# Layer-norm scale from Ln and Exp on ScalarE with a Newton step on VectorE, in a one-core language-model block

## Chip, cores and metric

One core of one Trainium2 chip. The metric is the device time of one execution in microseconds; the kernel before has a median of 913.18 us over 3 runs (912.86 to 915.55).

## What is computed

The input is 32 x 128 token ids. A bracket level (0 to 31) is found for each token by a clipped running sum, and the level's embedding is the first hidden row. Then follow a state-space block with residual and layer norm, and a mixture of experts, each fed by a layer norm. Cut to what matters:

```python
def _layernorm(x, eps=1e-05):
    m = jnp.mean(x, -1, keepdims=True); v = jnp.var(x, -1, keepdims=True)
    return (x - m) / jnp.sqrt(v + eps)

h = level_emb[levels] * 0.15                       # only 32 different rows
# state-space block on _layernorm(h): selective scan over 128 steps, 256 channels x 16 states
pre = scan_out @ w_out.T + b_out + _layernorm(h)
h = h + (pre - mu) * rsqrt(var + 1e-5) * gamma + beta         # norm 1
# 8 experts, top 2, capacity 1280 each, on _layernorm(h)      # norm 2
h = h + moe(_layernorm(h))
```

## The kernel before

Because the first hidden row depends on the level alone, a **prologue** works on a table of 32 levels (in 4 copies on 128 partitions): it normalises that table (line 1030 to 1039), projects it, and builds tables of decays and inputs per level. Then **8 chunks** of 512 tokens follow. In each, 16 steps expand the tables for the chunk's tokens by one-hot products on PE (`expand_ac` into the decay bank, `expand_b` into two scan banks used in turn); ACT turns decays into exponents (`decay_a`, line 874) and copies the C part (`copy_ca`, line 885); DVE scans (line 1232); POOL multiplies by C (lines 726 and 750; DVE takes three of 16 at line 1238); PE sums the states (line 1719). What ends a chunk runs inside the next two chunks' steps: the out projection and norm 1 (statistics, line 1269 variance, root on ACT at line 913, reciprocal on DVE at line 1292, application at line 1300), then norm 2 (variance again at line 1269, root at line 916, reciprocal at line 1313, the small product with the mean at line 1316, application on ACT at line 923), then routing of tokens to experts (lines 1328 to 1406), whose rows POOL scatters to memory. Last come the **expert tiles** (from about 504 us beside the last norms, alone from about 600 us): products on PE (lines 1800 to 1826), Gelu on ACT (line 945), Tanh for the gates (line 935).

The order is written out by hand. Each engine has a list of steps `q` from 0 to 31 per chunk, and constants say at which step a piece of the previous chunks' end stands: on ACT norm 1's root at step 20 and norm 2's at step 31 (`A_STD1`, `A_STD2`), on DVE norm 1's reciprocal at step 22 (`S_H - 1`) and norm 2's at step 0 of the chunk after (`S_NORM2`). Within an engine the order is fixed; between engines semaphores wait. An engine runs its list strictly in turn, so a late operation holds back all behind it. ScalarE's function tables are loaded by instructions that the program does not write; they stand in the trace as ACT_TABLE_LOAD with the line of the operation that needed them. On DVE, `link` is "signal, then wait for it", which makes the next operation wait for this one.

Of the kernel before, what the change touches and what calls it, by code (L numbers as in the profile page):

```python
# [24 lines left out]
COPIES = 4 * LEVELS  # L25
# [35 lines left out]
def program(nc, x_tok, level_emb, w_inT, b_in, w_dtT, b_dt, a_log, w_BT, b_B, w_CT, b_C, d_skip,  # L61
            w_outT, b_out, gamma, beta, router_wT, w1, w2, out):
    f32, bf16, f16, i32 = mybir.dt.float32, mybir.dt.bfloat16, mybir.dt.float16, mybir.dt.int32
    ALU, ACT, AX = mybir.AluOpType, mybir.ActivationFunctionType, mybir.AxisListType

    ctx = ExitStack()
    with ctx:
# [6 lines left out]
        def sem(name):  # L74
            return ctx.enter_context(nc.semaphore(name))
# [148 lines left out]
        nrm = sb("nrm", [P, 4, TILES])  # L224
# [22 lines left out]
        def tmp(parts, *dims):  # L247
# [24 lines left out]
        dbc = pro2[0:COPIES, 3168:3168 + NP]  # L272
# [3 lines left out]
        emb, h0, x0 = [  # L276
            weights[:, 0:4 * WSEC].bitcast(f32)[0:COPIES, k * HID:(k + 1) * HID] for k in range(13, 16)]
# [98 lines left out]
        def count_bank(cp):  # L376
# [8 lines left out]
        rows_init = sem("rows_init")  # L385
        vstep = sem("vstep")
        lev_out, lev_back = sem("lev_out"), sem("lev_back")
        p_var, p_std, p_x0, p_x0T, p_x0Ts, p_xs, p_x, p_z, p_xsT, p_xsTs, p_dbc, p_abs, p_exp = [
            sem(f"p_{k}") for k in ("var", "std", "x0", "x0T", "x0Ts", "xs", "x", "z", "xsT", "xsTs", "dbc", "abs", "exp")]
        p_zc, p_ez, p_eA, p_dtx, p_shift, p_before, p_hot, onehot_ready = [  # L390
            sem(f"p_{k}") for k in ("zc", "ez", "eA", "dtx", "shift", "before", "hot", "onehot")]
        ident_ready = sem("ident_ready")
# [4 lines left out]
        a_ready, a_copied, ca_ready, ca_copied = sem("a_ready"), sem("a_copied"), sem("ca_ready"), sem("ca_copied")  # L397
        b_ready, scan_done, sum_done, v_done = sem("b_ready"), sem("scan_done"), sem("sum_done"), sem("v_done")
        even_v, even_p, odd_p = sem("even_v"), sem("even_p"), sem("odd_p")
        pre_ready, hb_ready, var1, std1, t1_ready, h_ready = [  # L400
            sem(k) for k in ("pre_ready", "hb_ready", "var1", "std1", "t1_ready", "h_ready")]
        var2, std2, nrm2, x2_ready, hi_ready, logit_taken = [
            sem(k) for k in ("var2", "std2", "nrm2", "x2_ready", "hi_ready", "logit_taken")]
        hot_ready, cnt_taken, route_done, h_stored = [
            sem(k) for k in ("hot_ready", "cnt_taken", "route_done", "h_stored")]
        scattered = [sem(f"scattered{k}") for k in range(2)]
# [402 lines left out]
        def _(act):  # L809
            A = nc.scalar.activation  # L810

            act.wait_ge(p_var, 1)
            A(nrm[0:COPIES, 1, 0:1], nrm[0:COPIES, 0, 0:1], ACT.Sqrt).then_inc(p_std, 1)
            act.wait_ge(p_abs, 1)
            A(tmps[1], tmps[0], ACT.Exp, scale=-1.0).then_inc(p_exp, 1)
            act.wait_ge(ld_a, 16)
# [93 lines left out]
            def end_op(cp, q):  # L910
                if q == A_STD1:
                    act.wait_ge(var1, cp + 1)
                    A(nrm[:, 1, :], nrm[:, 0, :], ACT.Sqrt).then_inc(std1, 1)
                if q == A_STD2:
                    act.wait_ge(var2, cp + 1)
                    A(nrm[:, 1, :], nrm[:, 0, :], ACT.Sqrt).then_inc(std2, 1)
                if q == A_NORM2:
                    act.wait_ge(nrm2, cp + 1)

                    act.wait_ge(h_stored, 16 * (cp + 1))  # L920
                if q in (A_NORM2, A_NORM2 + 1):
                    for j in range(2 * (q - A_NORM2), 2 * (q - A_NORM2) + 2):
                        A(rows4[:, j, :], rows4[:, j, :], ACT.Identity, bias=nrm[:, 3, j:j + 1],
                          scale=nrm[:, 2, j:j + 1]).then_inc(x2_ready, 1)
                if q == A_HIGH:
                    act.wait_ge(x2_ready, TILES * cp + TILES)

                    wait(act, scattered[cp % 2], 16 * 2 * TILES * (cp // 2))
                    A(x_hi[cp % 2], rows4[:, :, :], ACT.Copy, scale=X_UP).then_inc(hi_ready, 1)
# [83 lines left out]
        def _(dve):  # L1013
            v = nc.vector
            n = [0]

            def done(ins):
                ins.then_inc(vstep, 1)
                n[0] += 1

            def after():
                dve.wait_ge(vstep, n[0])

            def link(ins):
                done(ins)
                after()


            dve.wait_ge(ld_emb, 64)
            link(v.tensor_scalar(h0[:, :], emb[:, :], TOK_SCALE, None, ALU.mult))  # L1030
# [4 lines left out]
            dve.wait_ge(ld_tok, 16)  # L1035
            link(v.tensor_copy(x_f, x_int))
            dve.wait_ge(p_std, 1)
            link(v.reciprocal(nrm[0:COPIES, 2, 0:1], nrm[0:COPIES, 1, 0:1]))
            v.tensor_scalar(x0[:, :], h0[:, :], mv[0:COPIES, 0, 0:1], nrm[0:COPIES, 2, 0:1], ALU.subtract,
                            ALU.mult).then_inc(p_x0, 1)  # L1040
            link(v.tensor_scalar(acc[0], x_f, 40.0, None, ALU.is_equal))
# [229 lines left out]
            def end_op(cp, q):  # L1271
                for j in range(TILES):
                    if q == S_STATS1[j]:

                        dve.wait_ge(pre_ready, TILES * cp + 2 * (j // 2) + 2)
                        stats(pre[:, j * HID:(j + 1) * HID], j)
                if q == S_GAMMA:
                    aggregate()
                if q in (S_GAMMA, S_GAMMA + 1):

                    if q == S_GAMMA:
                        if cp:
                            dve.wait_ge(a_ready, a_at["T", cp - 1, 1] + 1)
                        after()
                    for j in range(2 * (q - S_GAMMA), 2 * (q - S_GAMMA) + 2):
                        v.scalar_tensor_tensor(rows4[:, j, :], pre[:, j * HID:(j + 1) * HID], mv[:, j, 0:1],
                                               gamma_b[:, :], ALU.subtract, ALU.mult).then_inc(t1_ready, 1)
                    if q == S_GAMMA:
                        variance(var1)
                if q == S_H - 1:  # L1290
                    dve.wait_ge(std1, cp + 1)
                    done(v.reciprocal(nrm[:, 2, :], nrm[:, 1, :]))
                if q in (S_H, S_H + 1):

                    if q == S_H:
                        after()
                        dve.wait_ge(t1_ready, TILES * cp + TILES)
                        dve.wait_ge(hb_ready, cp + 1)
                    for j in range(2 * (q - S_H), 2 * (q - S_H) + 2):
                        v.scalar_tensor_tensor(rows4[:, j, :], rows4[:, j, :], nrm[:, 2, j:j + 1],  # L1300
                                               pre[:, j * HID:(j + 1) * HID], ALU.mult, ALU.add).then_inc(h_ready, 1)
                if q in (S_STATS2, S_STATS2 + 1):
                    if q == S_STATS2:
                        dve.wait_ge(h_ready, TILES * cp + TILES)
                    for j in range(2 * (q - S_STATS2), 2 * (q - S_STATS2) + 2):
                        stats(rows4[:, j, :], j)
                if q == S_STATS2 + 2:
                    aggregate()
                    variance(var2)
                if q == S_NORM2:  # L1310

                    dve.wait_ge(std2, cp + 1)
                    done(v.reciprocal(nrm[:, 2, :], nrm[:, 1, :]))
                if q == S_NORM2 + 1:
                    after()
                    v.scalar_tensor_tensor(nrm[:, 3, :], mv[:, :, 0], -1.0, nrm[:, 2, :], ALU.mult,
                                           ALU.mult).then_inc(nrm2, 1)
                if q == S_LOW:
                    dve.wait_ge(hi_ready, cp + 1)
                    v.scalar_tensor_tensor(x_lo[cp % 2], rows4[:, :, :], X_UP, x_hi[cp % 2], ALU.mult, ALU.subtract)  # L1320
# [614 lines left out]
```

## Time and profile before

| | before |
|---|---|
| median of 3 runs | 913.18 us |
| the profiled execution | 919.17 us, span 917.4 us |
| busy in it: PE, DVE, ACT, POOL | 708.5, 591.2, 472.4, 499.8 us |
| mean granted TensorE clock | 0.862 |

The profiled execution's own time is 0.65% above the median. Busy time is an average over the stages: DVE leads in the chunks, PE in the expert tiles.

### The profile page before, as it was taken

To read this page: it belongs to the slowest core of one execution; us is meant where nothing else is said; L and a number is where in the kernel's file an instruction comes from. 1 tells how busy PE (TensorE), PEld (TensorE's weight loads), DVE (VectorE), ACT (ScalarE), POOL (GpSimd) and SP (SyncE) were. 2 spreads that over 40 slices of the span, in tenths; PEclk is the share of its full clock that TensorE was granted. 3 is DMA by queue.
4 is the path that set the end of the run, shared out by engine and by line. 5 is a ranking of instruction groups with operands and counts; after the bars stand their busy time and mean duration, and the time that the engine had idled before them with its cause. 6 is when DMAs were issued, how large, how long until landed. Compare 5 with 4: busy or idle time off the path is not lost.

```text
span 917.4 us, 17822 instructions
## 1 busy us (share of the span) xinstructions
PE 708.5 (77%) x5348; PEld 455.5 (50%) x5349; DVE 591.2 (64%) x1148; ACT 472.4 (51%) x791; POOL 499.8 (54%) x428
## 2 busy tenths in 40 slices
PE   3143688776868669587785778799999999999992
PEld 1011132232413324133241556688888888888882
DVE  5999979788696886968879263665543333333330
ACT  3243345655456464554643817367755555555550
POOL 3377788766968878787796306342222323222222
PEclk9995677787877777768797888989999999999997
DMA  6999501001121121211202113355532333232322
GB/s 209 298 297 297 143 24 57 26 12 58 48 64 42 36 76 41 64 43 35 64 24 62 47 58 86 91 144 146 152 61 48 48 49 52 47 52 47 47 23 23
DMA packets 63984, 74.30 MB, mean 81 GB/s; under 512 B 5895, under 2 KB 57646, under 8 KB 63664
## 3 DMA queue, kind: packets, MB, share of 16 engines
q1 hardware_dynamic: 51632, 57.90, 21.9%
q0 software_dynamic: 12288, 15.58, 10.1%
q8 instruction: 36, 0.59, 0.3%
q14 instruction: 28, 0.23, 0.1%
HBM read 31.44 MB, written 43.52 MB: 82 GB/s over the span
## 4 chain that ended last, share of the span: by engine, by line
PE 58%; DVE 14%; ACT 9%; issue 6%; POOL 0%; DMA 0%; POOLq 0%; ACTq 0%; DVEq 0%
PE bank L1800 6%; PE bank L1802 6%; PE bank L1801 6%; PE ybank L1719 6%; DVE weights L1232 4%; PE pre L1732 4%; PE pre L1824 3%; PE pre L1826 3%; PE pre L1825 3%; PE ybank L1824 3%; PE ybank L1825 3%; PE ybank L1826 3%; PE bank L1661 2%; ACT arena L874 2%; PE bank L1700 2%
## 5 line engine op out<-in xcount | busy, mean ns | idle before, releaser
L772 POOL DMA_INDIRECT out<-arena x64 | 102.8, 1607 | 226.8 <-DVE arena L1531 197.4
L750 POOL TENSOR_TENSOR weights<-weights,arena 128x512 f32<-128x512 f32 x128 | 184.8, 1445 | 45.5 <-DVE weights L1238 30.2
L1800 PE MATMUL bank<-arena,weights 128*128 128x256 f16 x512 | 141.9, 277 | 14.9 <-issue 7.3
L945 ACT ACTIVATE arena<-bank 128x512 f32<-128x512 f32 x128 | 76.4, 597 | 131.9 <-PE bank L1802 126.9
L1512 DVE SCALAR_TENSOR_TENSOR arena<-arena 128x512 f16<-128x512 f32 x128 | 87.4, 690 | 85.6 <-ACT arena L949 85.3
L1801 PE MATMUL bank<-arena,weights 128*128 128x256 f16 x512 | 141.3, 276 | 0.0
L1802 PE MATMUL bank<-arena,weights 128*128 128x256 f16 x512 | 140.9, 275 | 0.0
L874 ACT ACTIVATE arena<-bank 128x504 f32<-128x504 f32 x100 | 59.4, 594 | 128.4 <-PE bank L1661 125.4
L1661 PE MATMUL bank<-arena 64*128 64x256 f16 x256 | 61.1, 328 | 54.3 <-DVE arena L1155 15.2
L1719 PE MATMUL ybank<-weights,sel 128*32 128x512 f32 x512 | 98.7, 857 | 0.0
L726 POOL TENSOR_TENSOR weights<-weights,arena 128x504 f32<-128x504 f32 x55 | 70.7, 1285 | 49.1 <-DVE weights L1232 47.3
L1232 DVE TENSOR_TENSOR_SCAN weights<-arena,bank 128x512 f32<-128x512 f32 x58 | 70.1, 1209 | 35.5 <-issue 18.2
L949 ACT ACTIVATE arena<-arena 128x512 f16<-128x512 f32 x128 | 80.6, 630 | 5.0
L1824 PE MATMUL ybank<-weights,arena 128*128 x256 | 70.4, 275 | 0.0
L1826 PE MATMUL ybank<-weights,arena 128*128 x256 | 70.4, 275 | 0.0
L1825 PE MATMUL ybank<-weights,arena 128*128 x256 | 70.3, 275 | 0.0
L1824 PE MATMUL pre<-weights,arena 128*128 x256 | 69.8, 273 | 0.0
L1825 PE MATMUL pre<-weights,arena 128*128 x256 | 69.8, 273 | 0.0
L1826 PE MATMUL pre<-weights,arena 128*128 x256 | 69.8, 273 | 0.0
L1700 PE MATMUL misc<-arena 96*128 96x256 f16 x128 | 40.2, 331 | 29.8 <-DVE weights L1232 29.7
L1800 PEld LDWEIGHTS bank<-arena,weights 128*128 x512 | 50.2, 98 | 24.2 <-issue 16.7
L1662 PE MATMUL bank<-arena 64*128 64x256 f16 x256 | 61.9, 329 | 0.0
(285 smaller groups left out, 1602.3 us busy)
## 6 DMA issues: line engine op xcount, KB each, us to landing
dispatch_rows<-weights SPq DMA_DIRECT2D x18, 1192.5 KB, 16.3
arena<-in_w SPq DMA_DIRECT2D x64, 256.0 KB, 3.3
arena<-dispatch_rows SPq DMA_DIRECT2D x33, 265.0 KB, 2.9
out<-rows SPq DMA_DIRECT2D x8, 512.0 KB, 3.2
weights<-in_a_log SPq DMA_DIRECT2D x1, 2048.0 KB, 10.5
weights<-level_scratch SPq DMA_DIRECT2D x1, 1024.0 KB, 5.6
out<-arena POOLq DMA_INDIRECT x64, 3.8
weights<-in_w_inT SPq DMA_DIRECT2D x2, 256.0 KB, 2.9
```

The costliest lines, as they stand in the source:

```text
L750: g.tensor_tensor(pair, pair, c_sb[c % 2].unsqueeze(1).to_broadcast([P, 2, PAIRS]), ALU.mult).then_inc(odd_p, 1)
L772: g.indirect_dma_start(out=out, out_offset=bass.IndirectOffsetOnAxis(tok_i[s][:, k:k + 1], 0), in_=y_sb[s][:, k, :], in_offset=None, compu ...
L949: A(h_hi[s][:, 2 * b:2 * b + 2, :], g_sb[b].rearrange("p (j t) -> p j t", j=2), ACT.Copy, scale=H_UP).then_inc(f_hi, 1)
L1232: v.tensor_tensor_scan(odd_part(n_), aslot(n_), item_bank("B", n_, 0)[:, :], 0.0, ALU.mult, ALU.add).then_inc(scan_done, 1)
L1512: v.scalar_tensor_tensor(h_lo[s][:, 2 * b:2 * b + 2, :], g_sb[b].rearrange(pair, j=2), H_UP, h_hi[s][:, 2 * b:2 * b + 2, :], ALU.mult, ALU ...
L1719: last = mm(ybank[32 * m:32 * m + 32, :], sel[:, blk, :], both_parts(g0 + m // 2, m % 2), start=False, stop=(blk == 3))
L1800: mm(o, wh, x_T[s][:, 0, c, :], start=(c == 0), stop=False)
L1801: mm(o, wh, x_T[s][:, 1, c, :], start=False, stop=False)
L1802: last = mm(o, wl, x_T[s][:, 0, c, :], start=False, stop=(c == 1))
L1824: mm(o, hh, wh, start=(j == 0), stop=False)
L1825: mm(o, hh, wl, start=False, stop=False)
L1826: last = mm(o, hl, wh, start=False, stop=(j == 7))
```

## The change

The sum of variance and epsilon, v, stands in `nrm[:, 0, :]`. Before, ScalarE took its square root and VectorE the reciprocal of that. Now ScalarE takes Ln(v) and then Exp(-0.5 Ln(v)), which is the inverse root, and VectorE improves this r by one Newton step, r (1.5 - 0.5 r r v), in three operations. It is done at all three places: prologue, norm 1 and norm 2. ScalarE waits between its two operations on a new semaphore. Nothing else moves.

```diff
@@ ScalarE, prologue
-            A(nrm[0:COPIES, 1, 0:1], nrm[0:COPIES, 0, 0:1], ACT.Sqrt).then_inc(p_std, 1)
+            A(nrm[0:COPIES, 1, 0:1], nrm[0:COPIES, 0, 0:1], ACT.Ln).then_inc(p_log, 1)
+            act.wait_ge(p_log, 1)
+            A(nrm[0:COPIES, 1, 0:1], nrm[0:COPIES, 1, 0:1], ACT.Exp, scale=-0.5).then_inc(p_std, 1)
@@ ScalarE, end_op
                 if q == A_STD1:
                     act.wait_ge(var1, cp + 1)
-                    A(nrm[:, 1, :], nrm[:, 0, :], ACT.Sqrt).then_inc(std1, 1)
+                    A(nrm[:, 1, :], nrm[:, 0, :], ACT.Ln).then_inc(log1, 1)
+                    act.wait_ge(log1, cp + 1)
+                    A(nrm[:, 1, :], nrm[:, 1, :], ACT.Exp, scale=-0.5).then_inc(std1, 1)
                 if q == A_STD2:
                     act.wait_ge(var2, cp + 1)
-                    A(nrm[:, 1, :], nrm[:, 0, :], ACT.Sqrt).then_inc(std2, 1)
+                    A(nrm[:, 1, :], nrm[:, 0, :], ACT.Ln).then_inc(log2, 1)
+                    act.wait_ge(log2, cp + 1)
+                    A(nrm[:, 1, :], nrm[:, 1, :], ACT.Exp, scale=-0.5).then_inc(std2, 1)
@@ VectorE
+            def refine(better, root, x):
+
+                link(v.scalar_tensor_tensor(better, root, -0.5, root, ALU.mult, ALU.mult))
+                link(v.tensor_tensor(better, better, x, ALU.mult))
+                done(v.scalar_tensor_tensor(better, better, 1.5, root, ALU.add, ALU.mult))
@@ VectorE, prologue
-            link(v.reciprocal(nrm[0:COPIES, 2, 0:1], nrm[0:COPIES, 1, 0:1]))
+            refine(nrm[0:COPIES, 2, 0:1], nrm[0:COPIES, 1, 0:1], nrm[0:COPIES, 0, 0:1])
+            after()
@@ VectorE, end_op, at S_H - 1 and at S_NORM2
-                    done(v.reciprocal(nrm[:, 2, :], nrm[:, 1, :]))
+                    refine(nrm[:, 2, :], nrm[:, 1, :], nrm[:, 0, :])
```

## Rows read from the trace of the kernel before

**Rows 1.** The page's chain that ended last, by engine.
```profile
PE 58%; DVE 14%; ACT 9%; issue 6%; POOL 0%; DMA 0%; POOLq 0%; ACTq 0%; DVEq 0%
```

**Rows 2.** Busy time by stretch: length, then PE, PEld, DVE, ACT, POOL, clock, DMA.
```profile
45.00:103.00 58.00, 24.66 (x129) 7.75 (x127) 56.32 (x43) 24.18 (x37) 43.45 (x22) 0.77 1.10 294
...
206.00:263.00 57.00, 42.50 (x249) 16.68 (x249) 47.24 (x91) 30.60 (x53) 42.87 (x35) 0.76 0.14 45
```

**Rows 3.** Groups of instructions on ACT: line, operation, count, busy us, mean ns, idle before.
```profile
L874 ACT ACT_TABLE_LOAD x13 | 16.7, 1283 | 0.2
...
L913 ACT ACT_TABLE_LOAD x8 | 10.3, 1283 | 0.1
L916 ACT ACT_TABLE_LOAD x7 | 9.0, 1283 | 0.1
...
L945 ACT ACT_TABLE_LOAD x2 | 2.6, 1283 | 0.0
```

**Rows 4.** Timeline of ACT in the prologue: start us, us, line, operation, idle before.
```profile
5.66 0.20 ACT L813 ACTIVATE nrm<-nrm 128x1 f32<-128x1 f32 x1 [3.58 <-DVE nrm L1033]
5.88 1.28 ACT L815 ACT_TABLE_LOAD   x1
```

**Rows 5.** The chain near a second norm: start us, us, what.
```profile
272.90 1.28 ACT L916
...
274.42 1.28 ACT L874
```

**Rows 6.** Timeline of ACT at the first expert tiles and last second norm.
```profile
506.44 1.28 ACT L945 ACT_TABLE_LOAD   x1
...
548.26 0.21 ACT L916 ACTIVATE nrm<-nrm 128x4 f32<-128x4 f32 x1 [11.60 <-DVE nrm L1269]
```

**Rows 7.** The chain in the same stretch.
```profile
504.01 1.28 ACT L935
...
548.48 1.28 ACT L945
```

**Rows 8.** Timeline of DVE at a first norm's reciprocal.
```profile
260.08 0.16 DVE L1292 RECIPROCAL nrm<-nrm 128x4 f32<-128x4 f32 x1
260.28 0.88 DVE L1362 TENSOR_TENSOR weights<-dif,top 128x32 f32<-128x32 f32 x1
...
261.27 1.28 DVE L1366 CAST weights<-tok_f 128x4 int32<-128x4 f32 x1
```

**Rows 9.** Timeline of POOL beside it.
```profile
260.00 1.11 POOL L726 TENSOR_TENSOR weights<-weights 128x504 f32<-128x504 f32 x1
261.25 1.27 POOL L750 TENSOR_TENSOR weights<-weights,arena 128x512 f32<-128x512 f32 x1
```

**Rows 10.** Timeline of DVE at a second norm's reciprocal.
```profile
280.93 0.15 DVE L1313 RECIPROCAL nrm<-nrm 128x4 f32<-128x4 f32 x1
281.11 1.09 DVE L1316 SCALAR_TENSOR_TENSOR nrm<-mv,nrm 128x4 f32<-128x4 f32 x1
282.13 1.21 DVE L1232 TENSOR_TENSOR_SCAN weights<-arena,misc 128x512 f32<-128x512 f32 x1
```

**Rows 11.** Timeline of POOL beside it.
```profile
281.10 1.08 POOL L726 TENSOR_TENSOR weights<-weights,arena 128x504 f32<-128x504 f32 x1 [1.04 <-DVE weights L1232]
282.35 1.27 POOL L750 TENSOR_TENSOR weights<-weights,arena 128x512 f32<-128x512 f32 x1 [0.17 <-ACT arena L874]
```

**Rows 12.** One line's instructions: duration min/median/max ns, first and last start.
```profile
L1316 DVE SCALAR_TENSOR_TENSOR nrm<-mv,nrm x8: 161/1086/1096, 168.5 to 550.5; 128x4 f32<-128x4 f32 x8
```

**Rows 13.** Timeline of DVE in the last chunk, dependent operations with POOL idle.
```profile
540.33 0.19 DVE L1335 SCALAR_TENSOR_TENSOR hot<-cs,eq 128x32 bf16<-128x32 f32 x1
540.55 0.19 DVE L1351 SCALAR_TENSOR_TENSOR lg<-hot,lg 128x32 f32<-128x32 bf16 x1
```

**Rows 14.** Timelines of DVE and PE in the prologue.
```profile
7.61 0.42 DVE L1044 COPY weights<-misc 128x256 f32<-128x256 f32 x1 [0.46 <-PE misc L1609]
...
8.67 2.04 PE L1615 MATMUL ybank<-weights 128*128 128x256 f32 x4 [1.17 <-DMA weights<-in_b_in]
```

More of the change, by code:

```diff
@@ L387, in program @@
         lev_out, lev_back = sem("lev_out"), sem("lev_back")
-        p_var, p_std, p_x0, p_x0T, p_x0Ts, p_xs, p_x, p_z, p_xsT, p_xsTs, p_dbc, p_abs, p_exp = [
-            sem(f"p_{k}") for k in ("var", "std", "x0", "x0T", "x0Ts", "xs", "x", "z", "xsT", "xsTs", "dbc", "abs", "exp")]
+        p_var, p_log, p_std, p_x0, p_x0T, p_x0Ts, p_xs, p_x, p_z, p_xsT, p_xsTs, p_dbc, p_abs, p_exp = [
+            sem(f"p_{k}") for k in ("var", "log", "std", "x0", "x0T", "x0Ts", "xs", "x", "z", "xsT", "xsTs", "dbc", "abs", "exp")]
         p_zc, p_ez, p_eA, p_dtx, p_shift, p_before, p_hot, onehot_ready = [
@@ L399, in program @@
         even_v, even_p, odd_p = sem("even_v"), sem("even_p"), sem("odd_p")
[L400 to L403, printed above, removed]
+        pre_ready, hb_ready, var1, log1, std1, t1_ready, h_ready = [
+            sem(k) for k in ("pre_ready", "hb_ready", "var1", "log1", "std1", "t1_ready", "h_ready")]
+        var2, log2, std2, nrm2, x2_ready, hi_ready, logit_taken = [
+            sem(k) for k in ("var2", "log2", "std2", "nrm2", "x2_ready", "hi_ready", "logit_taken")]
         hot_ready, cnt_taken, route_done, h_stored = [
@@ L1312, in end_op @@
                     dve.wait_ge(std2, cp + 1)
-                    done(v.reciprocal(nrm[:, 2, :], nrm[:, 1, :]))
+                    refine(nrm[:, 2, :], nrm[:, 1, :], nrm[:, 0, :])
                 if q == S_NORM2 + 1:
```

## The prediction

> **What bounds the kernel now.** I read the chain that ended last first: PE carries 58% of it, DVE 14%, ACT 9% [rows 1]. These shares mix stages with different limits, so the busy times by stage come next. In the stretch of the first whole chunk DVE is busy 56.3 of 58 us; in a middle chunk, which takes 57 us, DVE is busy 47.2, PE 42.5, POOL 42.9 and ACT 30.6 [rows 2]. No engine is full in the middle chunks: the chain hops from a scan on DVE to PE, to ACT and back, because the two scan banks and the one decay bank let little run ahead. So a microsecond put into DVE or ACT in such a place is likely to be a microsecond of the whole. After the last chunk only the expert products remain, which hold no norm, and the change can't touch them.
>
> Three places of the chain carry the norms. (a) ACT around the second norm: table load 1.28, square root 0.20 [rows 4], table load 1.28, then the decay exponent that PE waits for; the reader is to see that the two loads stand in the chain 1.52 us apart, with only the root between them [rows 5]. The same pair stands in the chain six times, once in each chunk from the second to the seventh. (b) DVE at the first norm's reciprocal, at 260.08 us, with no idle time before or behind it [rows 8]. (c) DVE at the second norm's reciprocal, at 280.93: a scan ends just before, and the scan at 282.13 starts as soon as the small product behind it is done [rows 10].
>
> **The change, part by part.** Each of 17 norm steps (one in the prologue, two in each of 8 chunks) swaps ACT Sqrt for Ln and Exp, and DVE's reciprocal for three operations of the same tiny size, each of which needs the one before.
>
> *Table loads.* In the kernel before, 28 loads are the price of Exp and Sqrt taking turns: 13 ahead of the decay, 8 and 7 ahead of the two roots [rows 3]. Whether the change removes them hangs on which table serves Ln. The tail tells how tables are chosen: at 504.01 one was loaded for Tanh, and at 506.44 another for Gelu [rows 6, 7]. Yet Gelu has two loads in all [rows 3], the second at 548.48 behind the last roots, although Tanh and Gelu take turns through all the expert tiles. So the Gelu table serves Tanh too, and the choice at 504.01 did not look ahead to the next function; it took the first table for the function at hand. By the same habit Ln gets a table for Ln, and Exp right behind it gets the Exp table. I take it so: Exp decay, load, Ln, load, Exp, decay. The count of loads per norm stays at two; the second now stands inside the norm step instead of ahead of the decay.
>
> The Trainium skill (ScalarE: Activation LUTs, section "Table sets: the hidden batching unit") says that one set holds both exp and ln and that Ln then Exp costs one load; and the skill (ScalarE activation tables: per-element evaluation and per-set limits, section "Table sets in the compiler and the runtime") has the back end place loads by the longest run. By these rules nearly all loads of the chunks would go; the two loads at 504.01 and 506.44 speak against the longest run here. It is the first rival below.
>
> *ACT, second norm.* One more tiny ACTIVATE, 0.20 us, and 0.02 between [rows 4]: +0.22 us in the chain. Six chunks: **+1.3**. The new wait (log2, log1) is on ACT's own Ln. Behind it are queued the Exp, the C copy, a weight copy and the next decay; POOL's even product, PE's next expansion and DVE's low weight half wait for those. At the second norm they come 0.22 later, no more.
>
> *ACT, first norm.* There the C copy used to run between the two loads; now it comes 1.5 us later (load and Exp ahead of it). The decay behind it still comes only 0.22 later, and it is the decay that PE waits for. DVE holds the chain there. I cost it at nothing; without that cover it is 0.22 in each of 7 chunks, or 1.5 in each (10 in all) if the C copy itself became awaited.
>
> *DVE, price of one refinement.* Uncontended, dependent tiny operations follow each other at 0.22 us [rows 13], so three in place of one cost +0.44. But two-input operations on DVE are held up by POOL: the TENSOR_TENSOR at 260.28 took 0.88 us and ended at 261.16 when POOL's product (260.00 to 261.11) did; the CAST at 261.27 took 1.28 and ended with POOL's next [rows 8, 9]. The RECIPROCAL at 260.08 ran in 0.16 in the midst of the same POOL product. The small product at 281.11 took 1.09 beside a POOL product that ran from 281.10 to 282.18 [rows 10, 11]; over its 8 executions it has 161 ns at the least and 1086 in the median [rows 12]. All three operations that replace the reciprocal read two tensors in SBUF. So an operation that POOL could not hold becomes three that it can. The Trainium skill (GPSIMD Engine Reference, section "Key points") says the same of two-input operations on VectorE; it makes no other sum.
>
> *First norm, worked out at 260.08.* First operation held to 261.13; the second fits the gap before 261.25; the third is held to 262.5. But what followed was held too, to 262.5, and POOL then has nothing left to run: the product and the CAST now run at 0.2 each. The gate product that started at 262.46 starts near 263.05: +0.6. Seven chunks: **+4.2**.
>
> *Second norm, worked out at 280.93.* The first operation ends at 281.08, before POOL starts. The second is held to 282.2, where the product at 281.11 used to end. The third slips in before POOL's next at 282.35, and the product behind it is held until that ends at 283.6. The scan of 282.13 starts at 283.6: +1.5. A PE expansion waits for that scan. The norm's own applications on ACT wait for the same product and slip equally. Six chunks: **+9.0**. The seventh second norm comes behind the last scan, where DVE waits for ACT and PE anyway: nothing.
>
> Bounds of these two from the nearest rows: 0.44 each if POOL is never in the way; if each of three is held for one product of 1.1 to 1.27 us, 3.5 less what follows free, that is 2.3 and 2.7.
>
> *Prologue.* The second load and the Exp, 1.28 + 0.20 + 0.02 [rows 4], and 0.44 on DVE: 1.9. PE waited there for a DMA until 8.67, while DVE had its copy done at 8.03 [rows 14]: 0.6 hidden. **+1.3**; DVE carries the stretch behind it.
>
> *Boundary to the experts.* The seventh second norm now leaves the Exp table active, ahead of time, and by the trace's order the load at 504.01 for Tanh, which is in the chain [rows 7], is either gone (if the Exp table serves Tanh) or stays. No row shows Exp and Tanh in turn. But the table chosen at 504.01 was neither the root's nor Gelu's, and Exp's is the only other that the program is known to load; so I take the load as gone: **-1.3**; 0 at the other end.
>
> *Last chunk.* First norm's refinement with POOL idle, in DVE's chain: **+0.4**. Its Exp load hides beside the work that DVE has ahead of the refinement. Second norm: before, one table served both roots, and the Gelu load followed [rows 6, 7]. Now Ln (its load hidden in the wait of 11.6 us), load, Exp, Gelu load: 1.28 + 0.22 = **+1.5** in the chain.
>
> *Sum:* 1.3 + 4.2 + 1.3 + 9.0 - 1.3 + 0.4 + 1.5 = **+16.4 us**. The profiled execution took 919.2 us (span 917.4), so it would take 935.6; that execution is 0.65% above the median of 913.2, so the same ratio (1.0178) gives 929.5.
>
> The Trainium skill (ScalarE: Activation LUTs, section "What ACT_TABLE_LOAD costs") adds 1.38 us of drain to each load; here the next ACTIVATE starts 0.01 us behind the 1.28, so the row decides. With the page's figure the loads added in the prologue and the last chunk would make the sum 1.4 larger, an estimate.
>
> **Rivals.**
> *1. One table serves Ln and Exp (not slower).* Place: ACT at the six second norms of the chain. Both loads go there, 2.56 less 0.22 for the Exp: -2.35 x 6 = -14.1. Prologue: no second load, 0.64 of work against 0.6 hidden: 0. DVE's +4.2, +9.0 and +0.4 remain, the Tanh load stays (0), the last second norm costs +0.2. Sum -0.3, about 913; with DVE at 0.44 each (5.7) it is -7.8, 905. It decides as soon as DVE's extra is under 14 us. For it: the pairing itself. Against it: the two loads at 504.01 and 506.44.
> *2. POOL hardly holds the new operations.* 13 x 0.44 = 5.7 in place of 13.2: sum 8.9, 922; 918 if the slack of the chunks swallows half. For it: the first of three finds POOL idle in every second norm. Against it: the median of 1086 ns of the neighbour [rows 12].
> *3. POOL holds each of them, and the order never lets one slip in.* 7 x 2.3 + 6 x 2.7 = 32.3, with the other 3.2 it is 35.5: 949.
>
> **How the numbers follow.** Forecast 929.5, between 923 and 937: 0.55. Rival 2, down to 916: 0.18. Rival 3, above 937: 0.15. Rival 1: 0.09, spread from 905 to 916. Within the noise for other reasons: 0.03. The range 917 to 942 leaves out the far end of rival 3 and nearly all of rival 1. About 0.3% (2.7 us) is what a measurement can tell from no change. Faster by more: 0.07 (most of rival 1). Within: 0.08. Slower: 0.85.
>
> **What would show it.** Loads on ACT: still about 33, one ahead of Ln and one ahead of the new Exp, none ahead of the decay. If there are under 10, rival 1 is on. The three new operations: medians well over 0.16 us for the second or third beside POOL products shows the hold; 0.16 to 0.2 in all shows rival 2. The scan behind the second norm should start about 2.7 us after the refinement's first operation, instead of 1.2 after the reciprocal [rows 10]. Chunks should take 59 to 60 us instead of 57 to 58. Whether Tanh still has a load shows the boundary. The prediction is wrong in its core if Ln and Exp share a table, or if the chunks' length stays although DVE does more.

## Result, and the profile after

The changed kernel takes 938.09 us (median of 4 runs, 933.12 to 940.50), beside 913.51 us (912.86 to 915.55) for the kernel before on the same chip. The ratio is 1.027, with a 95% interval of 1.024 to 1.030. Measured again beside the experiments it took 936.24 us (6 runs), ratio 1.022 (1.019 to 1.025). The forecast was 929.5 us with a range of 917 to 942: sign and range hold, the size is too small by 7 to 9 us.

The profiled execution took 940.24 us, 21.1 us more than that of before (919.17), where the sum of the prediction was 16.4. The page of the changed kernel (span 938.5 us), its busy time and its chain by engine (beside rows 1):

```profile
PE 720.4 (77%) x5348; PEld 460.4 (49%) x5349; DVE 609.9 (65%) x1182; ACT 478.4 (51%) x811; POOL 501.0 (53%) x428
...
PE 58%; DVE 14%; ACT 7%; issue 7%; DMA 1%; POOL 0%; POOLq 0%; ACTq 0%; DVEq 0%; SPq 0%
```

The whole grew by 21.1 us, DVE's busy time by 18.7 (from 591.2). A middle chunk now takes 60.09 us instead of 57.20, first scan to first scan. Its row, to be held against the second of rows 2:

```profile
207.00:267.00 60.00, 44.08 (x253) 17.28 (x251) 50.17 (x95) 32.44 (x58) 43.26 (x35) 0.74 0.13 43
```

**Table loads.** Groups of instructions on ACT in the changed kernel (beside rows 3):

```profile
L915 ACT ACT_TABLE_LOAD x8 | 10.3, 1283 | 0.1
L917 ACT ACT_TABLE_LOAD x8 | 10.3, 1283 | 0.1
L920 ACT ACT_TABLE_LOAD x8 | 10.3, 1283 | 0.1
L922 ACT ACT_TABLE_LOAD x8 | 10.3, 1283 | 0.1
L951 ACT ACT_TABLE_LOAD x2 | 2.6, 1283 | 0.0
...
```

Lines 915 and 920 are Ln, 917 and 922 the new Exp, 951 is Gelu; the prologue has one more of each. Every norm loads once for each of the two; the decay (line 876) and Tanh (line 941) load nothing. So Ln and Exp did not share a table here, and the table of Exp serves the decay behind it and Tanh. There are 36 loads where 33 were: the 28 ahead of the decay and the roots, two in the prologue, one for Tanh and two for Gelu. The three more stand in the last chunk, one in its first norm and two in its second; at the second norm ahead of them the new load takes the place of Tanh's.

**A second norm.** DVE, then POOL, beside rows 10 and 11:

```profile
346.79 0.14 DVE L1036 SCALAR_TENSOR_TENSOR nrm<-nrm 128x4 f32<-128x4 f32 x1
346.96 1.11 DVE L1037 TENSOR_TENSOR nrm<-nrm 128x4 f32<-128x4 f32 x1
348.10 0.16 DVE L1038 SCALAR_TENSOR_TENSOR nrm<-nrm 128x4 f32<-128x4 f32 x1
348.30 1.20 DVE L1328 SCALAR_TENSOR_TENSOR nrm<-mv,nrm 128x4 f32<-128x4 f32 x1
349.42 1.21 DVE L1244 TENSOR_TENSOR_SCAN weights<-arena,misc 128x512 f32<-128x512 f32 x1
```
```profile
346.96 1.08 POOL L726 TENSOR_TENSOR weights<-weights,arena 128x504 f32<-128x504 f32 x1 [1.19 <-DVE weights L1244]
348.21 1.27 POOL L750 TENSOR_TENSOR weights<-weights,arena 128x512 f32<-128x512 f32 x1 [0.17 <-ACT arena L876]
```

The second operation ends with POOL's first product (348.04), the third slips in before POOL's next, and the product of line 1328 ends with that one (349.48). The scan starts 2.63 us after the refinement's first operation; before it started 1.20 after the reciprocal [rows 10]: +1.43. Four of the six second norms inside the chunks look like this; at 287.71 and 466.21 the held operation is the third, and the scan starts 1.45 and 2.67 us after the first operation.

**A first norm**, beside rows 8 and 9, DVE and then POOL:

```profile
325.47 1.05 DVE L1036 SCALAR_TENSOR_TENSOR nrm<-nrm 128x4 f32<-128x4 f32 x1
326.55 0.16 DVE L1037 TENSOR_TENSOR nrm<-nrm 128x4 f32<-128x4 f32 x1
326.75 1.17 DVE L1038 SCALAR_TENSOR_TENSOR nrm<-nrm 128x4 f32<-128x4 f32 x1
...
328.40 0.69 DVE L1259 TENSOR_TENSOR arena<-ybank,arena 128x512 f32<-128x512 f32 x1
```
```profile
325.38 1.11 POOL L726 TENSOR_TENSOR weights<-weights 128x504 f32<-128x504 f32 x1
326.64 1.26 POOL L750 TENSOR_TENSOR weights<-weights,arena 128x512 f32<-128x512 f32 x1
```

First and third operation are held to the end of a POOL product, the second fits between, and the small operations behind run at 0.2: from the first operation to the gate product (line 1259) it takes 2.93 us, 0.55 more than the 2.38 of before. Three of the seven first norms inside the chunks have this pattern of held, free, held; three have 0.15, 0.94, 0.16 and then 1.20 for the product behind (2.78 us to the gate product, 0.40 more than before), and one has 0.13, 1.17, 1.01. At the last of the seven, at 500.51, what follows does not run free, because POOL has a third product to do there:

```profile
502.90 1.09 POOL L726 TENSOR_TENSOR weights<-weights 128x504 f32<-128x504 f32 x1
```

The product behind the norm (line 1374) takes 1.04 us beside it and the CAST 1.27 beside the next one, so the gate product comes 4.82 us after the first operation: 2.45 more than the 2.37 of before.

**Where the 21.1 us lie.** The cleanest cut is between two scans: the first scan of chunk 3 and the last scan of all. Between them lie six second norms and six first norms. Timeline of DVE, the two scans of the kernel before:

```profile
167.14 1.22 DVE L1232 TENSOR_TENSOR_SCAN weights<-arena,bank 128x512 f32<-128x512 f32 x1 [4.50 <-issue]
...
501.86 1.22 DVE L1232 TENSOR_TENSOR_SCAN weights<-weights,misc 128x512 f32<-128x512 f32 x1
```

and of the changed kernel:

```profile
167.85 1.22 DVE L1244 TENSOR_TENSOR_SCAN weights<-arena,bank 128x512 f32<-128x512 f32 x1 [2.63 <-issue]
...
517.18 1.22 DVE L1244 TENSOR_TENSOR_SCAN weights<-weights,misc 128x512 f32<-128x512 f32 x1
```

That is 334.7 and 349.3 us. I call it the long stretch below. What is left is the first scan (47.49 in place of 46.26: +1.2), chunks 1 and 2 (120.4 in place of 120.9: -0.5), and the tail, which is the time from the end of the last scan to the end of the span: 420.1 in place of 414.3, +5.8. In sum 1.2 - 0.5 + 14.6 + 5.8 = 21.1.

### The profile page after: what moved, and what is told of

The parts are those of the page before. It is cut to its first block, busy times and chain, and to the rows that moved or that the text cites. A ratio compares the mean times of both kernels' runs of the same rounds, so it can differ in the third digit from the quotient of the medians.

```text
span 938.5 us, 17876 instructions
## 1 busy us (share of the span) xinstructions
PE 720.4 (77%) x5348; PEld 460.4 (49%) x5349; DVE 609.9 (65%) x1182; ACT 478.4 (51%) x811; POOL 501.0 (53%) x428
## 4 chain that ended last, share of the span: by engine, by line
PE 58%; DVE 14%; ACT 7%; issue 7%; DMA 1%; POOL 0%; POOLq 0%; ACTq 0%; DVEq 0%; SPq 0%
PE bank L1812 6%; PE bank L1814 6%; PE bank L1813 6%; PE ybank L1731 6%; PE pre L1744 4%; DVE weights L1244 4%; PE pre L1838 3%; PE pre L1836 3%; PE pre L1837 3%; PE ybank L1836 3%; PE ybank L1837 3%; PE ybank L1838 3%; PE bank L1673 2%; ACT arena L876 2%; PE bank L1712 2%
## 5 line engine op out<-in xcount | busy, mean ns | idle before, releaser
L1673 PE MATMUL bank<-arena 64*128 64x256 f16 x256 | 62.9, 336 | 45.3 <-DVE arena L1167 15.2
L726 POOL TENSOR_TENSOR weights<-weights 128x504 f32<-128x504 f32 x49 | 56.8, 1159 | 13.0 <-DVE weights L1244 12.4
L1674 PE MATMUL bank<-arena 64*128 64x256 f16 x256 | 63.6, 337 | 0.0
```

The costliest lines, as they stand in the source:

```text
L726: g.tensor_tensor(segs(even_part(n_))[:, :, 1:], segs(odd_part(n_))[:, :, 0:SEQ // 2 - 1], segs(caslot(n_))[:, :, 1:], ALU.mult).then_inc( ...
```

## Experiments

All were timed beside the kernel before (medians 914.2 to 914.5 us). Single executions of the kernel before scatter from 910.0 to 919.9 us; so under 0.3% I read the stretches of the profiles rather than the times. Three kernels without any change in the long stretch tell how far it can be trusted, below.

**ScalarE's part alone.** Ln and Exp write the root, DVE keeps its reciprocal.

```diff
-A(nrm[:, 1, :], nrm[:, 0, :], ACT.Sqrt).then_inc(std2, 1)
+A(nrm[:, 1, :], nrm[:, 0, :], ACT.Ln).then_inc(log2, 1)
+act.wait_ge(log2, cp + 1)
+A(nrm[:, 1, :], nrm[:, 1, :], ACT.Exp, scale=0.5).then_inc(std2, 1)
```

> The ScalarE part alone: Ln, then Exp(+0.5 Ln) gives the root, and VectorE's one reciprocal stays. My theory (the count of loads per norm stays at two, each norm in the chain pays one tiny ACTIVATE more, the cost of the change is mainly VectorE's): prologue 0.9, six second norms 1.3, last chunk 1.5, boundary -1.3 to 0, in all 2.4 to 3.7 us; if what the experts' start cost in the changed kernel beyond the forecast (about 5 us) comes with ScalarE's part, up to 9. So 916 to 922. Rival (moving the second load into the norm step uncovers it at every norm, 1.5 x 13 = 20): 933.

Measured: 916.11 us, ratio 1.0026 (1.0006 to 1.0047), at the lower end of what the theory expected (916 to 922). The long stretch is 333.9 us. So the second table load inside the norm and the 0.22 us of the Exp cost nothing that can be read in the chunks.

**VectorE's part alone.** Square root as before; the refinement stands behind the reciprocal, so there are four operations.

```diff
 def refine(better, root, x):
+    link(v.reciprocal(root, root))
     link(v.scalar_tensor_tensor(better, root, -0.5, root, ALU.mult, ALU.mult))
     link(v.tensor_tensor(better, better, x, ALU.mult))
     done(v.scalar_tensor_tensor(better, better, 1.5, root, ALU.add, ALU.mult))
```

> The VectorE part alone: ScalarE keeps Sqrt, VectorE takes the reciprocal and then the three operations of the Newton step, so one dependent operation more than in the changed kernel (0.2 us each). Theory: seven first norms at 0.8, six second norms at 1.7, last chunk 0.7, prologue 0: +16.5, 930. Rival (the new operations cost their own 0.22 us each and are not held by POOL): 14 x 0.66 = 9, 922. If the loads of the changed kernel carry its cost, under 918.

Measured: 932.39 us, ratio 1.020 (1.0177 to 1.0222), long stretch 351.1 us, +16.4. The theory expected 930. The cost of the change in the chunks is here, on DVE, and not in the second load.

**Three operations of the same number and order, of a kind that POOL doesn't hold.** The whole of ScalarE's part (Exp with scale 0.5, so that it writes the root), and three linked reciprocals in place of the three operations.

```diff
-link(v.scalar_tensor_tensor(better, root, -0.5, root, ALU.mult, ALU.mult))
-link(v.tensor_tensor(better, better, x, ALU.mult))
-done(v.scalar_tensor_tensor(better, better, 1.5, root, ALU.add, ALU.mult))
+link(v.reciprocal(better, root))
+link(v.reciprocal(better, better))
+done(v.reciprocal(better, better))
```

> As the changed kernel (Ln, Exp, three dependent operations on VectorE), but the three are RECIPROCALs of one SBUF tensor, which POOL does not hold up in the trace of the kernel before. Theory (the hold by POOL costs 13.2 less 5.7): 7.5 us under the changed kernel, 930 or less where that takes 938. Each of the three should take 0.15 to 0.17 us beside a POOL product. Rival (number and dependence of the operations cost, not the hold): same as the changed kernel, 938.

Measured: 922.24 us, ratio 1.0079 (1.0052 to 1.0105); long stretch 334.3 us, no change at all. The theory expected 7.5 us less than in the changed kernel; it is 15.0 less in the long stretch. Groups of instructions on DVE in this kernel:

```profile
L1038 DVE RECIPROCAL nrm<-nrm 128x4 f32<-128x4 f32 (+1 forms) x17 | 3.0, 177 | 0.6
L1037 DVE RECIPROCAL nrm<-nrm 128x4 f32<-128x4 f32 (+1 forms) x17 | 3.0, 177 | 0.6
L1036 DVE RECIPROCAL nrm<-nrm 128x4 f32<-128x4 f32 (+1 forms) x17 | 2.7, 161 | 1.7 <-ACT nrm L815 1.6
```

and the same lines in the changed kernel:

```profile
L1037 DVE TENSOR_TENSOR nrm<-nrm 128x4 f32<-128x4 f32 (+1 forms) x17 | 9.9, 580 | 0.6
L1038 DVE SCALAR_TENSOR_TENSOR nrm<-nrm 128x4 f32<-128x4 f32 (+1 forms) x17 | 8.2, 482 | 0.6
...
L1036 DVE SCALAR_TENSOR_TENSOR nrm<-nrm 128x4 f32<-128x4 f32 (+1 forms) x17 | 5.2, 304 | 1.7 <-ACT nrm L815 1.6
```

Same count, same links: 8.7 us of reciprocals against 23.3 us. And the 0.44 us that two more operations take even without a hold vanish too. Timeline of DVE at a second norm of the kernel with three reciprocals:

```profile
281.32 0.15 DVE L1036 RECIPROCAL nrm<-nrm 128x4 f32<-128x4 f32 x1
281.51 0.18 DVE L1037 RECIPROCAL nrm<-nrm 128x4 f32<-128x4 f32 x1
281.72 0.18 DVE L1038 RECIPROCAL nrm<-nrm 128x4 f32<-128x4 f32 x1
281.94 0.67 DVE L1328 SCALAR_TENSOR_TENSOR nrm<-mv,nrm 128x4 f32<-128x4 f32 x1
282.52 1.21 DVE L1244 TENSOR_TENSOR_SCAN weights<-arena,misc 128x512 f32<-128x512 f32 x1
```

and of POOL beside it:

```profile
281.50 1.08 POOL L726 TENSOR_TENSOR weights<-weights,arena 128x504 f32<-128x504 f32 x1 [1.13 <-DVE weights L1244]
```

Two of the three run inside POOL's product (281.50 to 282.58) in 0.18 each. The small product (line 1328) starts later than before and ends with POOL's (282.61), after 0.67 in place of 1.09 us: the scan starts 1.20 us after the first reciprocal, as before the change. What the time still shows (0.79%, 7.2 us) lies outside the long stretch; in the profiled execution most of it is in the tail: 419.6 us, +5.3.

**One table for both functions.** The changed kernel with its loads written out: the joint set of Ln and Exp from the start, Gelu's ahead of the first expert tile, the joint set again for the last chunk's two norms, and then Gelu's.

```diff
+joint = lambda: nc.scalar.preload_act_table_set("natural_log_exp_and_others")
+gelu = lambda: nc.scalar.preload_act_table_set("gelu_and_others")
+joint()
 act.wait_ge(p_var, 1)
...
+gelu()
 act.wait_ge(scan_done, NG)
 take_x(0, 0, 0)
...
 if q == A_STD1:
+    if cp == NCHUNK - 1:
+        joint()
...
+if q == A_STD2 and cp == NCHUNK - 1:
+    gelu()
```

> The changed kernel with its table loads placed by hand: one table that serves Ln and Exp for prologue and chunks, Gelu's for the experts, four loads in all. Theory by the chain: 2 x 1.28 off each of six second norms (15.4), prologue 1.3 off, and about 1.3 at the last norm: 18 us under the changed kernel, 920 where that takes 938. Rival (ScalarE had slack there, the loads were hidden): same as the changed kernel within 3 us, 935 or more. Rival 1 of the prediction as a whole said 913.

Measured: 912.13 us, ratio 0.9996 (0.9972 to 1.0019). Groups of instructions on ACT, all loads of this kernel:

```profile
L812 ACT ACT_TABLE_LOAD x2 | 2.6, 1283 | 0.7 <-PEq L1944 0.7
L813 ACT ACT_TABLE_LOAD x2 | 2.6, 1283 | 0.0
```

Four in place of 36. The long stretch is 329.1 us: 20.2 less than in the changed kernel and 5.6 less than before. This is rival 1 of the prediction, made true; its sum of "-0.3, about 913" is what the time says. The expectation above, 18 us under the changed kernel, was too small. Its profiled execution was the shortest of its twelve (909.9 us), so the stretch says more than that span.

**The same without the Newton step.** Exp writes the inverse root straight to where the norms read it, and DVE has no operation at all. The refinement is left out, so the norms' scale is as exact as Ln and Exp are.

```diff
-A(nrm[:, 1, :], nrm[:, 1, :], ACT.Exp, scale=-0.5).then_inc(std2, 1)
+A(nrm[:, 2, :], nrm[:, 1, :], ACT.Exp, scale=-0.5).then_inc(std2, 1)
...
-refine(nrm[:, 2, :], nrm[:, 1, :], nrm[:, 0, :])
```

> Loads by hand as in the run with one table, and no Newton step: Exp writes the inverse root itself and VectorE has no operation there, not even the reciprocal. By the chain: 2.35 off each of six second norms (14.1), nothing left on VectorE (13 x 0.2 off where it holds the chain, 2.6), last chunk about 0: 16 to 17 under the kernel before, 897. Rival (with the loads gone something else is late next at the second norm, PE's or VectorE's own work): half of it, 905.

Measured: 905.98 us, ratio 0.9894 (0.9863 to 0.9926); long stretch 324.2 us. It is faster than both kernels, but the theory's 897 missed: half of the gain came, as its rival said (905). With the loads gone the Newton step costs 4.9 us in the long stretch.

**The last chunk's norms and the second norm ahead of them, alone.** The condition below stands at both norms, on both engines; everything else is as before.

```diff
+if cp >= NCHUNK - 1:    # second norm: cp >= NCHUNK - 2
+    A(..., ACT.Ln) ... A(..., ACT.Exp, scale=-0.5) / refine(...)
+else:
+    A(..., ACT.Sqrt) / done(v.reciprocal(...))
```

> The change in the last chunk's two norms and the second norm before them alone (the three that stand beside the first expert tiles); prologue and all others as before. By the prediction's terms -1.3 + 0.4 + 1.5 = +0.6, 914.5. In the two traces the stretch from the last scan to the end became 5.8 us longer; if these three norms cause that, +5.8, 919.

Measured: 920.66 us, ratio 1.0048 (1.0026 to 1.0070), that is +4.4 us where the prediction's steps give 0.6.

**All but those.** Prologue, seven first and six second norms.

> The complement: the change in the prologue and in the 13 norms that stand beside chunks, the last three norms as before. By the prediction's terms 15.8, 930; in the two traces the last scan started 15.3 us later. If the longer tail comes from those three norms, 929 to 930. If it comes from what the chunks' delay does to the start of the experts (when rows arrive, TensorE's clock), it is there too, 934 or more.

Measured: 931.13 us, ratio 1.0177 (1.0148 to 1.0206): +16.2, long stretch 349.0 us, tail 413.4. So the longer tail comes from the last three norms and not from the delay of the chunks. The two parts add to 20.6 us, beside 19.8 for the changed kernel measured in the same rounds.

> The changed kernel itself once more, beside the two that follow, so that their differences are read on one chip. The ScalarE part alone gave 1.0026 and the VectorE part alone 1.020 (with one reciprocal more per norm, 14 x 0.2 = 2.8 us). If the two parts add, the changed kernel is at 1.0026 + 1.020 - 1 - 0.003 = 1.0195, 932; if they make each other worse, it stays near 1.027, 938.

Measured: 936.24 us, ratio 1.0217 (1.0186 to 1.0247).

**First norms alone, second norms alone** (chunks 1 to 7 and 1 to 6, with the same condition, `cp < NCHUNK - 1` and `cp < NCHUNK - 2`).

> The change at the first norms of chunks 1 to 7 alone; the prologue, all second norms and the last chunk keep square root and reciprocal. By the prediction's working each costs 0.6 us: 7 x 0.6 = 4.2, 918.4 from 914.2. By the changed kernel's trace (2.8 us longer chunks, of which the stretch behind the second norm shows 1.43) a first norm can cost up to 1.3 with what it shifts: 9, 923. If POOL's hold has no part in first norms, 0.4 each: 917.

> The change at the second norms of chunks 1 to 6 alone. By the prediction's working 1.5 on VectorE and 0.22 on ScalarE each: 6 x 1.72 = 10.3, 924.5 from 914.2. With ScalarE's part free, as the run of it alone suggests: 6 x 1.43 = 8.6, 922.8. If a chunk's slack swallowed the delay, as it did with three reciprocals: 914 to 916.

Measured: 921.23 us, ratio 1.0061 (1.0038 to 1.0084), and 920.48 us, ratio 1.0053 (1.0035 to 1.0072). Long stretches 341.0 and 339.3 us. The second norms thus cost half of the 8.6 to 10.3 us expected. The two scans that bound it, first norms alone:

```profile
166.65 1.22 DVE L1250 TENSOR_TENSOR_SCAN weights<-arena,bank 128x512 f32<-128x512 f32 x1 [3.03 <-issue]
...
507.60 1.21 DVE L1250 TENSOR_TENSOR_SCAN weights<-weights,misc 128x512 f32<-128x512 f32 x1
```

and second norms alone:

```profile
163.57 1.22 DVE L1250 TENSOR_TENSOR_SCAN weights<-arena,bank 128x512 f32<-128x512 f32 x1 [2.56 <-issue]
...
502.91 1.21 DVE L1250 TENSOR_TENSOR_SCAN weights<-weights,misc 128x512 f32<-128x512 f32 x1
```

Alone they cost 6.3 and 4.6 us, together 14.6: they don't add.

**Both norms of the last chunk alone, and the second norm ahead of them alone** (`cp == NCHUNK - 1`; `cp == NCHUNK - 2` at the second norm).

> The change at the two norms of the last chunk alone. Everything ahead of the last scan stays as before. Directly 0.4 (VectorE) and 1.5 (a second load ahead of the second norm's end): 916.1 from 914.2. If the longer wait of TensorE also lowers its clock in the tile behind it (0.61 in place of 0.74), 0.8 more: 917. If the first tile and the four projections are at the lower clock because of it, 920.

> The change at the second norm of the chunk before the last alone, where the Exp table then serves Tanh. By the prediction one load less on the path: 914.2 - 1.3 = 912.9. If the transfer of the dispatch rows is next to end, only 0.5 to 0.9 is gained: 913.5. If the earlier start changes the clock of the first tile and the four projections as in the changed kernel (8.8 us for the projections in place of 4.8 to 7.9), 915 to 918.

Measured: 919.07 us, ratio 1.0039 (1.0019 to 1.0059), that is +3.6 us (1.7 to 5.4), and 917.52 us, ratio 1.0021 (1.0002 to 1.0040), +1.9 us (0.2 to 3.7). The last chunk's cost is there, and larger than 1.9. The gain at the boundary doesn't show in the time, where 912.9 or 913.5 was expected; what the profiles say of it stands below.

**The long stretch of all profiled executions:**

| kernel | long stretch, us | against before |
|---|---|---|
| before | 334.7 | |
| no change inside it: last norms / last chunk / boundary | 334.7 / 334.1 / 334.5 | 0.0 / -0.6 / -0.2 |
| ScalarE's part alone | 333.9 | -0.8 |
| ScalarE's part and three reciprocals | 334.3 | -0.4 |
| second norms alone | 339.3 | +4.6 |
| first norms alone | 341.0 | +6.3 |
| all but the last norms / changed kernel, twice | 349.0 / 349.3, 349.2 | +14.3 / +14.6, +14.5 |
| VectorE's part alone (four operations) | 351.1 | +16.4 |
| one table | 329.1 | -5.6 |
| one table, no Newton step | 324.2 | -10.5 |

Equal code agrees within 0.6 us, so each line but the first few is well outside the scatter.

## Why the prediction was right and where it was wrong

**Tables: right.** It took two loads per norm, none ahead of the decay and none for Tanh, from the order of the loads at Tanh and Gelu [rows 6, 7]; the rows above show just that. "About 33" is the count before; the prediction's own steps (two at each of 17 norms and two for Gelu) give the 36 that came. And no load costs more than its 1.28 us here: the Gelu load at 567.91 below ends at 569.19, and the ACTIVATE behind it starts at 569.20.

**Hold by POOL: right and shown, its price not at every norm.** The worked patterns, "held, fits the gap, held" and "free, held, slips in, product held", stand in the rows above nearly to a tenth, +0.55 for 0.6 and +1.43 for 1.5. Not every norm follows them: one of the six second norms costs 0.25 and three of the seven first norms 0.4. Two first norms cost far more than 0.6, up to the gate product: at 500.51 "POOL then has nothing left to run" failed and it is 2.45, and in chunk 2 (at 151.82), where no small operations follow that could run free, it is 2.30 us in place of 0.52. That the hold makes the cost is shown by exchanging nothing but the kind of operation: 14.6 us with operations that POOL holds, -0.4 with as many reciprocals. The Trainium skill (GPSIMD Engine Reference, section "Key points") speaks of two-input operations of VectorE; the trace agrees, with 23.3 against 8.7 us over 17 norms.

**The chunks: the sum right, its split not.** For the long stretch the steps give 6 x 0.6 + 1.3 + 9.0 = 13.9; it grew by 14.6. But ScalarE's "+1.3" at the second norms is not there when that part runs alone (-0.8). Second norms alone cost 4.6 and not 10.3, first norms alone 6.3 and not 3.6, and the two together 3.7 more than their sum. The step that failed is "The gate product that started at 262.46 starts near 263.05: +0.6", taken for the whole price of the step: the shift does not end there, and where POOL has more to run it is not the price even at the gate product. The 2.45 at 500.51 comes in all three executions with the norms of all chunks up to the last changed, and 0.5 at the same norm when first norms alone are changed, so about 1.9 of the 3.7 us that only the pair costs lie there. Later operations of DVE meet another part of POOL's list. An example from the changed kernel, DVE and then POOL:

```profile
261.58 2.18 DVE L1266 SCALAR_TENSOR_TENSOR weights<-arena,weights 128x512 f16<-128x512 f32 x1
```
```profile
262.09 1.11 POOL L726 TENSOR_TENSOR weights<-weights 128x504 f32<-128x504 f32 x1
```

and the same operation in the kernel before:

```profile
256.69 0.66 DVE L1254 SCALAR_TENSOR_TENSOR weights<-arena,weights 128x512 f16<-128x512 f32 x1
```
```profile
257.53 1.10 POOL L726 TENSOR_TENSOR weights<-weights 128x504 f32<-128x504 f32 x1
```

Before it had 0.84 us ahead of POOL's product and was through in 0.66; now it has 0.51, takes 2.18 and ends 0.56 behind POOL's product. At 380.69 it takes 2.35 in the same way. With a lead that is a third of a microsecond shorter the operation cost 1.5 us more there. The lead alone doesn't decide: at 203.58 and 350.55 the same operation starts 0.14 to 0.16 us ahead of POOL's product and takes 0.66, and POOL's product is the longer one (1.65 and 1.45 us). Which of the two waits is not explained by these rows. Nor is it shown operation by operation where the delay is given back, as behind the second norms alone (half of 6 x 1.43); that later gains and losses of this kind make up the difference is argued. With the first norms priced too low, the second too high and 3.7 us that only the pair costs, it is luck that the sum for the chunks came out right.

**Prologue: right where it was worked out, open at its end.** +1.3 forecast. The projection that waited for a DMA until 8.67 starts at 9.87 in the changed kernel, behind the load, the Exp and the three operations as worked out: +1.20. The first scan comes 1.23 later in these two executions. But it starts between 45.84 and 47.65 us in six executions whose prologue is unchanged, and between 46.13 and 47.49 in three with the changed one: in some a later transfer (`in_a_log`) is what ScalarE's large Exp of the prologue waits for. So no run shows that the 1.3 us reach the chunks.

**Boundary: about right.** Forecast -1.3 for the Tanh load. In the kernel with the change there alone, ACT's Tanh at 505.12 starts without a load, 1.13 us from the last scan to the first copy of rows in place of 2.34. The first tile behind it took 0.84 more in that execution. From the last scan to the second tile's copy, six executions with the Tanh load take 11.87 to 14.21 us (mean 13.1), six without take 10.92 to 12.78 (mean 11.9): -1.1, beside a scatter of 2 us. The two kernels with loads by hand, which have no Tanh load either, took 13.1 and 11.8.

**Last chunk: the term that was mis-sized.** The direct part stands as forecast. Timeline of ACT in the changed kernel, beside rows 6 and 7:

```profile
566.17 0.21 ACT L920 ACTIVATE nrm<-nrm 128x4 f32<-128x4 f32 x1 [9.16 <-DVE nrm L1281]
566.39 1.28 ACT L922 ACT_TABLE_LOAD   x1
...
567.91 1.28 ACT L951 ACT_TABLE_LOAD   x1
569.20 0.60 ACT L951 ACTIVATE arena<-bank 128x512 f32<-128x512 f32 x1
```

From the end of the last projection to that Gelu it takes 17.81 us in place of 15.90: +1.9, as 0.4 + 1.5 said. What the prediction didn't have is TensorE's clock. Three stretches of the changed kernel (the four projections, from there to the Gelu, from there to the next tile's copy; columns as in rows 2):

```profile
542.57:551.39 8.82, 8.82 (x21) 4.91 (x20) 0.76 (x2) 1.88 (x2) 0.00 (x0) 0.51 0.00 0
551.39:569.20 17.81, 10.91 (x95) 9.05 (x95) 16.00 (x73) 5.96 (x8) 0.78 (x1) 0.97 0.28 87
569.20:576.64 7.44, 6.70 (x43) 5.10 (x44) 2.17 (x4) 4.90 (x9) 5.61 (x7) 0.61 0.40 143
```

of the kernel before:

```profile
525.94:533.88 7.94, 7.94 (x22) 4.47 (x20) 0.99 (x3) 1.88 (x2) 0.00 (x0) 0.57 0.00 0
533.88:549.78 15.90, 10.90 (x95) 9.07 (x95) 14.64 (x65) 1.70 (x4) 0.00 (x0) 1.00 0.24 72
549.78:556.39 6.61, 5.88 (x43) 4.61 (x44) 2.95 (x8) 4.90 (x9) 4.66 (x5) 0.74 0.59 207
```

and of the kernel with the last chunk's norms alone changed:

```profile
524.84:529.68 4.84, 4.84 (x22) 2.95 (x20) 0.98 (x3) 1.88 (x2) 0.00 (x0) 1.00 0.00 0
...
547.47:554.93 7.46, 6.72 (x42) 5.12 (x43) 2.17 (x4) 4.90 (x9) 5.63 (x7) 0.59 0.40 143
```

Third stretch: PE waits 6.9 of 17.8 us in place of 5.0 of 15.9, and behind that wait the granted clock is 0.6 in place of 0.74 (1.2 and 2.4 GHz are its two levels, so a larger share of that stretch is at the lower one): +0.8. The stretch takes 7.33 to 7.46 us in all six executions with two separate loads in the last chunk's second norm, and 6.34 to 7.00 in the six whose last chunk is unchanged. The tile behind it takes 10.96 to 11.44 us in the first six and 10.88 to 10.96 in the others. With these two the last chunk costs 2.7 to 3.0 in the changed kernel instead of 1.9. First stretch: the same four projections take 4.84 us at a clock of 1.00 and 8.82 at 0.51, and this differs between executions of all kernels, with and without the change. The tail of 420.1 us holds the largest of these values (8.82); measured again, the changed kernel had 7.93 there and a tail of 416.8. The 5.8 us by which the tail grew between the two profiled executions are, in order of time, 0.9 up to the second tile's copy (where the boundary should have gained), 0.4 from there to the projections, 0.9 in them, 1.9 and 0.8 as above, and 0.9 behind. So about half of it is the last chunk's, and some of the rest is scatter.

**What stays open.** The last norms alone were timed at +4.4 us (2.4 to 6.4), and the direct parts give 2.8 - 1.1 = 1.7. The boundary alone was timed at +1.9 us, though the tail in its profile, 411.4 us, is the shortest of all fourteen. Of six executions with the changed boundary whose tables load by themselves, four had the projections at 0.51 to 0.57, and of six without, one. An earlier start of the first tile might thus make the lower clock likelier, which would be worth up to 2 us; that is a guess from twelve executions, no run here settles it.

**Rival 1** was not what the program did, but priced rightly: made by hand it came out at 912.1 us. In the long stretch, though, it is better than its sum (-5.6 against 6 x -2.35 + 3.6 + 9.0 = -1.5). Part of that is seen: without loads the engines meet at other times, and at three of the six second norms the next scan starts 1.9 to 2.8 us after the chunk's first one, where it takes 3.6 to 3.8 at the others. The Trainium skill (ScalarE: Activation LUTs, section "Table sets: the hidden batching unit") has Ln and Exp in one set at one load; the traces agree that the set exists and serves both (4 loads in all), and show that the loads the program got by itself did not use it (36).

## What to carry to other kernels

A function pair that could share a table shares it only if the loads in the trace say so: count them by line, and where they alternate, name the joint set by hand. Here that alone was worth 20 to 25 us to the changed kernel (ratio 1.022 and 1.027 against 0.9996; 20.2 us in the long stretch), and with it the plain Ln and Exp beat square root and reciprocal by 1.1%. A tiny operation on VectorE is not priced by its own 0.16 us but by its kind and by what POOL is doing: three reciprocals cost nothing beside a running POOL product where three operations on two tensors mostly cost 0.4 to 1.4 us a norm (0.25 to 2.45 in all), and then shift all behind them, for better or worse: in the chunks first norms alone cost 6.3 us and second norms alone 4.6, both together 14.6.

## What the runs showed of the hardware that I had not expected

- A hold absorbs work that is put ahead of it: the product of line 1328 took 1.09 us behind one reciprocal and 0.67 behind three, and the scan started at the same time. "Three dependent operations at 0.22" was no lower bound.
- Reading two tensors is not the border of what is held: a CAST of one 128x4 tensor took 1.28 us beside a POOL product [rows 8], and 0.17 when POOL was through (at 328.29 in the changed kernel), while the RECIPROCALs of the same size beside POOL took 0.15 to 0.18 in the rows above.
- TensorE at the beginning of a stage can run at half its clock in one execution and at full clock in the next of the same kind: the four projections took 4.84 to 4.85 us at 1.00 in seven of the profiled executions, 7.93 to 7.94 at 0.57 in three, 8.78 to 8.82 at 0.51 in three, and 5.74 at 0.83 in one. Together with the time of chunks 1 and 2, which lay between 116.0 and 121.0 us, this makes most of the scatter between the stretches of single executions; two kernels with the same code up to the last norms had 117.2 and 120.9 us in chunks 1 and 2.
